# Attention inside tokens: values written to diagonal blocks, two score blocks among the value projections, and a 512-column product at each fourth position

**Profiler page.** The page is one execution under the profiler, slowest core; times in us unless marked ns, Lnnn a source line. Parts: engine busy times, 40 slices in busy tenths (PEclk is TensorE's granted clock), DMA queues, the critical chain, the costliest instruction groups (busy, mean ns, idle before and its releaser), DMA issues. The chain is left out here.

```text
span 2517.3 us, 39184 instructions
## 1 busy us (share of the span) xinstructions
PE 2370.0 (94%) x13576; PEld 2007.1 (80%) x13576; DVE 1445.7 (57%) x2894; ACT 1093.2 (43%) x2565; POOL 918.5 (36%) x954
## 2 busy tenths in 40 slices
PE   7999999999999999979999999799899979999977
PEld 5888888888888888758888888588679967888855
DVE  5666666666666666666666666532443255666654
ACT  4444444444444444455544444300234225556531
POOL 6333333333333323225343342222117525455432
PEclk9999999999999999989999999899895579999988
DMA  4111111100111110021111100110150020000011
GB/s 135 41 41 40 40 40 40 37 21 27 40 40 40 40 40 9 9 77 59 43 50 42 42 33 1 63 53 19 36 149 1 1 65 14 22 23 13 1 26 38
DMA packets 83903, 97.42 MB, mean 39 GB/s; under 512 B 9056, under 2 KB 60384, under 8 KB 83808
## 3 DMA queue, kind: packets, MB, share of 16 engines
q1 hardware_dynamic: 83808, 96.15, 12.8%
HBM read 89.84 MB, written 6.29 MB: 38 GB/s over the span
## 5 line engine op out<-in xcount | busy, mean ns | idle before, releaser
L107 PE MATMUL quad<-self_w_lo,self_hT_hi 128*128 128x512 f32 (+1 forms) x1024 | 353.2, 345 | 0.0
L109 PE MATMUL quad<-self_w_hi,self_hT_hi 128*128 128x512 f32 (+1 forms) x1024 | 346.3, 338 | 0.0
L108 PE MATMUL quad<-self_w_hi,self_hT_lo 128*128 128x512 f32 (+1 forms) x1024 | 345.8, 338 | 0.0
L392 POOL TENSOR_TENSOR self_ms<-self_ss,self_epsilon 128x4 f32<-128x4 f32 x128 | 69.0, 539 | 546.3 <-DVE self_ss L465 542.0
L108 PEld LDWEIGHTS quad<-self_w_hi,self_hT_lo 128*128 128x128 f32 x1024 | 195.0, 190 | 24.0
L107 PEld LDWEIGHTS quad<-self_w_lo,self_hT_hi 128*128 128x128 f32 x1024 | 195.1, 191 | 23.8
L109 PEld LDWEIGHTS quad<-self_w_hi,self_hT_hi 128*128 128x128 f32 x1024 | 194.7, 190 | 21.4
L543 ACT ACTIVATE self_sq<-self_tok 128x512 f32<-128x512 f32 x128 | 80.7, 631 | 291.3 <-DVE self_tok L458 291.3
L554 ACT ACTIVATE self_probs<-quad,self_nmax 128x256 f32<-128x256 f32 x256 | 121.3, 474 | 187.5 <-DVE self_nmax L474 187.5
L1522 POOL TENSOR_SCALAR latent_probs<-latent_probs,latent_rsum 128x320 f32<-128x320 f32 x128 | 137.3, 1084 | 170.0 <-DVE latent_rsum L1580 170.0
L604 PE MATMUL quad<-self_kT,self_qT 128*128 128x256 f32 x512 | 150.5, 381 | 3.6 <-ACT self_probs L554 2.8
(11 more groups left out here) (329 smaller groups left out, 6561.3 us busy)
## 6 DMA issues: line engine op xcount, KB each, us to landing
self_raw<-in_L_attn_Wq_dram SPq DMA_DIRECT2D x16, 512.0 KB, 3.9
self_raw<-in_L_attn_Wk_dram SPq DMA_DIRECT2D x16, 512.0 KB, 4.9
self_raw<-in_L_attn_Wv_dram SPq DMA_DIRECT2D x16, 512.0 KB, 5.9
self_raw_o<-in_L_attn_Wo_dram SPq DMA_DIRECT2D x16, 512.0 KB, 6.5
context_raw_q<-in_L_xattn_q_dram SPq DMA_DIRECT2D x8, 1024.0 KB, 5.5
context_raw_o<-in_L_xattn_o_dram SPq DMA_DIRECT2D x8, 1024.0 KB, 5.2
experts_raw<-in_L_experts_dram SPq DMA_DIRECT2D x8, 1024.0 KB, 5.3
latent_raw<-in_L_xattn_q_dram SPq DMA_DIRECT2D x4, 768.0 KB, 4.8
```

Source lines behind the costliest of these rows:

```text
L107: pe.matmul(out, a_hi, b_lo, start=start, stop=False)
L108: pe.matmul(out, a_lo, b_hi, start=False, stop=False)
L109: return pe.matmul(out, a_hi, b_hi, start=False, stop=stop)
```

**Old kernel.**

- median of the runs: 2522.77 us
- profiled execution: 2519.34 us, span 2517.3 us
- TensorE busy: 2370.0 us (94%), 13576 matmul records
- VectorE, ScalarE, GpSimd busy: 1445.7, 1093.2, 918.5 us
- granted TensorE clock, mean: 0.945
- scores and weighing: 1897.16 us to about 2011.8 us
- granted clock, 1865 to 1885 us / 1885 to 1890 us / 1900 to 2010 us: 1.00 / 0.72 / 0.50
- DMA share, 1865 to 1870 / 1875 to 1880 / 1880 to 1885 us: 0.61 / 0.19 / 0.02

**Reference program.**

```python
def _L1_attn_ref(hidden_states, wq, bq, wk, bk, wv, bv, wl, bl):
    B, S, E = hidden_states.shape          # 4, 256, 512
    H, D = (NUM_HEADS, HEAD_DIM)           # 32, 16
    q = (hidden_states @ wq.T + bq).reshape(B, S, H, D)
    k = (hidden_states @ wk.T + bk).reshape(B, S, H, D)
    v = (hidden_states @ wv.T + bv).reshape(B, S, H, D)
    scores = jnp.einsum('bshd,bstd->bsht', q, k) / np.sqrt(D).astype(np.float32)
    probs = jax.nn.softmax(scores, axis=-1)
    context = jnp.einsum('bsht,bstd->bshd', probs, v).reshape(B, S, E)
    return context

x = x + _L1_attn_ref(_layernorm(x, axis=-1), ...)
```

**Patch.** Values are evicted straight into `value_blocks`, now one tile for all positions, which GpSimd first fills with zeros and then with the ones of each batch's own rows; GpSimd places no values later, and the tile `values` is gone. Scores go to other PSUM banks, so blocks 0 and 1 of them are issued after value chunks 1 and 2, with the softmax of block 0 and its exponential after chunk 2. In the loop scores run two blocks ahead of the weighing. From block 2 on, the scores have a product of 128x128 by 512 columns ahead of each fourth position, and so has all weighing, in each half; its result goes to a free PSUM bank and is not read. The weights' tile stays allocated for it.

```diff
+    SCORED_AFTER = (1, 2)
+    WIDE_EVERY = 4
...
-        values = sb("values", [P, SEQ, WIDE])
         query_blocks = sb("query_blocks", [P, RING, BLOCK, B, H])
-        value_blocks = sb("value_blocks", [P, RING, QC, BLOCK, B, WIDE])
+        value_blocks = sb("value_blocks", [P, SEQ, B, WIDE])
...
-        score_of = lambda m: core.quad[:, m % 2 * QC:(m % 2 + 1) * QC, :]
+        score_of = lambda m: core.scores if m % 2 else core.turns
...
-                       values[batch * H:(batch + 1) * H, :, d])
+                       value_blocks[batch * H:(batch + 1) * H, :, batch, d])
...
-                pool.memset(values[:, :, DH:WIDE], 1.0).then_inc(ones_ready, 1)
+                pool.memset(value_blocks[:], 0.0).then_inc(blank, 1)
                 pool.wait_ge(consts_loaded, 64)
+                pool.wait_ge(blank, 1)
+                for b in range(B):
+                    ins = pool.tensor_scalar(value_blocks[:, :, b, DH], value_blocks[:, :, b, DH], own[:, 1, b:b + 1], None,
+                                             ALU.add)
+                ins.then_inc(blank, 1)
...
-                mask_queries(0)
-                mask_queries(1)
                 for m in range(BLOCKS):
-                    place_values(m)
-                    if m + RING < BLOCKS:
-                        mask_queries(m + RING)
+                    mask_queries(m)
...
+                        elif c == SCORED_AFTER[0] + 1:
+                            softmax(0)
+
+                turn(0)
+                for m in range(1, BLOCKS):
                     softmax(m)
                     turn(m)
...
+                mask_queries(0)
+                mask_queries(1)
+                act.wait_ge(blank, 2)
...
+                    if c == SCORED_AFTER[0] + 1:
+                        exponent(0)
+                exponent(1)
                 for m in range(BLOCKS):
-                    act.wait_ge(shifted_ready, m + 1)
-                    act.activation(probs[:, m % 2, :], shifted[:, m % 2, :], ACT.Exp).then_inc(probs_ready, 1)
                     if m + RING < BLOCKS:
-                        mask_queries(m + RING)
-                    if m:
-                        copy_out(m - 1)
-                copy_out(BLOCKS - 1)
+                        exponent(m + RING)
+                    copy_out(m)
...
                     for i in range(BLOCK):
+                        if m >= RING and i % WIDE_EVERY == 0:
+                            wide_product()
                         for s in range(QC):
...
+                def wide_product():
...
+                    pe.matmul(core.proj[0][:, :], w.hi[:, 0, 0:P], w.hi[:, 0, :], start=True, stop=True)
...
                         for i in range(BLOCK):
+                            if i % WIDE_EVERY == 0:
+                                wide_product()
                             last = pe.matmul(core.outp[s][0:B * WIDE, i * H:(i + 1) * H],
-                                             value_blocks[:, m % 2, s, i, :, :].rearrange("p b d -> p (b d)"),
+                                             value_blocks[:, s * HALF + m * BLOCK + i, :, :].rearrange("p b d -> p (b d)"),
...
-                scores(0)
+                norm.tensor(pe)
+                pe.wait_ge(norm.hT_ready, norm.hT_done)
+                for j in range(3):
+                    for c in range(KC):
+                        project(j, c)
+                        if j == V and c in SCORED_AFTER:
+                            scores(SCORED_AFTER.index(c))
+                pe.wait_ge(proj_free, use_of(3, 0, 0) + RING)
+                pe.wait_ge(v_moved, KC * HALVES)
                 for m in range(BLOCKS):
-                    if m + 1 < BLOCKS:
-                        scores(m + 1)
+                    if m + RING < BLOCKS:
+                        scores(m + RING)
                     weigh(m)
```

More of the change, by code:

```diff
@@ L2282, in head_attention @@
         spread = [sb(f"spread_{n}", [P, H, HALF]) for n in "qk"]
-        context = sb("context", [B * WIDE, H, SEQ])
-        values = sb("values", [P, SEQ, WIDE])
         query_blocks = sb("query_blocks", [P, RING, BLOCK, B, H])
-        value_blocks = sb("value_blocks", [P, RING, QC, BLOCK, B, WIDE])
+        value_blocks = sb("value_blocks", [P, SEQ, B, WIDE])
+        w = Pair(nc, ctx, f"{name}_w", [P, KC, D])
         with ExitStack() as until_projected:
@@ L2289, in head_attention @@
             hT = Pair(nc, until_projected, f"{name}_hT", [P, KC, T])
-            w = Pair(nc, until_projected, f"{name}_w", [P, KC, D])
             raw = early("raw", [P, KC, D])
             stage = early("stage", [P, KC, T])
+        context = sb("context", [B * WIDE, H, SEQ])
         shifted = sb("shifted", [P, RING, QC * D])
@@ L2309, in head_attention @@
         spread_loaded = [sem(f"spread_{n}_loaded") for n in "qk"]
-        ones_ready = sem("ones_ready")
+        blank = sem("blank")
         queries_act = sem("queries_act")
         queries_pool = sem("queries_pool")
-        values_placed = sem("values_placed")
         score_ready = sem("score_ready")
@@ L2434, in lower_w @@
                         .then_inc(w_ready, 1)
[L2436 to L2455, removed]
                 def softmax(m):
@@ L2473, in turn @@
                         .then_inc(probsT_ready, 1)
-                for m in range(BLOCKS):
+                norm.vector(dve, lambda i: lower_w(0, FIRST_W.index(i)) if i in FIRST_W else None)
+                dve.wait_ge(consts_loaded, 64)
+                for j in range(3):
+                    scale = float(DH) ** -0.5 if j == 0 else 1.0
+                    for c in range(KC):
+                        if j == 1:
+                            dve.wait_ge(to_dram[c], 16)
+                        for i in range(HALVES):
+                            n = use_of(j, c, i)
+                            bank = core.proj[n % 2]
+                            if n == use_of(V, 0, 0):
+                                dve.wait_ge(blank, 2)
+                            dve.wait_ge(proj_ready, n + 1)
+                            if j < V:
+                                ins = dve.tensor_scalar(stage[:, c, i * D:(i + 1) * D], bank[:, :], bias[:, j, c:c + 1],
+                                                        scale, ALU.add, ALU.mult)
+                            else:
+                                for source, own_bias, out in value_places(c, i, bank, (2, 3)):
+                                    ins = dve.tensor_scalar(out, source, own_bias, None, ALU.add)
+                            ins.then_inc(proj_free, 1)
+                        if j < V:
+                            lower_w(j + 1, c)
+                        elif c == SCORED_AFTER[0] + 1:
+                            softmax(0)
+                turn(0)
+                for m in range(1, BLOCKS):
                     softmax(m)
@@ L2522, in mask_queries, with exponent, copy_out @@
                     ins.then_inc(queries_act, 1)
+                def exponent(m):
+                    act.wait_ge(shifted_ready, m + 1)
+                    act.activation(probs[:, m % 2, :], shifted[:, m % 2, :], ACT.Exp).then_inc(probs_ready, 1)
+                    if m + RING < BLOCKS:
+                        mask_queries(m + RING)
+                def copy_out(m):
+                    for s in range(QC):
+                        act.wait_ge(out_ready, m * QC + s + 1)
+                        at = s * HALF + m * BLOCK
+                        act.copy(context[:, :, at:at + BLOCK].rearrange("p h t -> p t h"),
+                                 by_token(core.outp[s][0:B * WIDE, :])).then_inc(out_copied, 1)
+                mask_queries(0)
+                mask_queries(1)
+                act.wait_ge(blank, 2)
                 for c in range(KC):
@@ L2530, in _ @@
                         ins.then_inc(v_moved, 1)
-                    if c in (1, 2):
-                        mask_queries(c - 1)
-                def copy_out(m):
-                    for s in range(QC):
-                        act.wait_ge(out_ready, m * QC + s + 1)
-                        at = s * HALF + m * BLOCK
-                        act.copy(context[:, :, at:at + BLOCK].rearrange("p h t -> p t h"),
-                                 by_token(core.outp[s][0:B * WIDE, :])).then_inc(out_copied, 1)
+                    if c == SCORED_AFTER[0] + 1:
+                        exponent(0)
@@ L2550, in _, with project @@
             @block.tensor
             def _(pe):
[L2552 to L2567, removed]
+                def project(j, c):
+                    pe.wait_ge(w_ready, j * KC + c + 1)
+                    for i in range(HALVES):
+                        n = use_of(j, c, i)
+                        pe.wait_ge(proj_free, n + 1)
+                        if n - RING >= use_of(V, 0, 0):
+                            pe.wait_ge(v_moved, n - RING - use_of(V, 0, 0) + 1)
+                        for k in range(KC):
+                            at, them = slice(c * P, (c + 1) * P), slice(i * D, (i + 1) * D)
```

(7 more changed lines are left out.)

**Effect.** Slower: a run takes 2.0% more time than it did.

The changed kernel takes 2570.85 us (median, 2568.69 to 2573.7) against 2522.15 us before in the same session: a ratio of 1.0196, 95% interval 1.0182 to 1.0211, 48.7 us more. The forecast was 2495 us.

The account below looks back on a forecast made before the run. TensorE sets the pace: 51 us narrow, 19 us wide and a few us of waits make about 75 us from 1906 to 1981, 30 us less, 2 left for losses. Prediction 2495 us, range 2484 to 2535.

Parts of the forecast that it names:

- That one wide product in four positions would keep the clock up: In the attention loop: clock up in most of it, about 75 us, ending at 1981 us instead of 2011.8.
- The price of a wide product: Each of the 88 added 512-column products in scores and weighing takes 0.23 us at upper clock, 0.43 at lower.
- the case in which the clock stays down: In the loop: 896 narrow and 88 wide records take 138 us from 1906, kernel about 2555 us; slower: chance 0.20.
- That narrow records follow the clock: In attention on TensorE: narrow records take 112 ns at clock 0.50, some 50 to 55 ns at 1.00.
- What the early score blocks bring: Among value projections: 128 score records partly fill TensorE's eviction waits but pull the clock down; projections end at 1906 us.
- GpSimd's 60.7 us of value placing: In the attention: this GpSimd work goes away, but TensorE did not wait for it.

**Why the prediction was wrong.**

**Main cause.** The 88 products of 512 columns (wide products) that the change puts between the narrow records of scores and weighing cost about 53 us and bring nothing, because the TensorE clock does not follow them. In the loop's records the granted clock is 0.50 from beginning to end, as before, with TensorE busy 100% of the time. With these products alone left out the loop of scores and weighing is over at 2009.73 us instead of 2063.65, and the kernel takes 2515.03 us instead of 2570.85.

**That one wide product in four positions would keep the clock up: wrong, and the step that failed.** The forecast of 2495 us had the clock up in most of the loop, and it rested on two things of the old trace: streams made only of wide products had 1.00 or came back to it (0.43 us apart at 1888.79 us, 0.23 at 1892.60), and the narrow records alone had 0.50 and never came back. Nothing there showed a mixture of the two, and I took the mixture to behave like its wide part. Even started at the upper clock, with the idle time ahead of the loop filled by 18 wide products, the mixture fell to 0.50 at about 1916 us, 5.5 us into the loop, and stayed there (2567.17 us). With a wide product at each position, in a loop that began at 0.50, it stayed there as well (2732.56 us). Which mixture, if any, would lift or hold it stays open. The Trainium skill (TensorE: Matmul & The Clock Gate, "What's actually happening") says that the engine is throttled by default and that activity releases it, to 2.4 GHz from 1.2; the two levels are those of the trace. In the loop TensorE was busy 100% of the time in every stretch, and the granted clock stayed at 0.50 all the same: a full busy share in the profile did not go with the upper clock here.

**The price of a wide product: mis-sized.** I took it as 0.43 us at the lower clock, the distance between starts inside a stream of such products, and wrote 2555 us for the case in which the clock stays down. From its start to the next record it measured 0.57 us in weighing and 0.72 in scores, 0.61 on average: 88 x 0.61 = 54 us instead of 38. By this and a start 2.9 us later the loop was over at 2062.6 us instead of the 2044 of that case. The kernel took 16 us more than 2555, as the parts around the loop vary by some us. What goes beyond 0.43 us is a price of changing between narrow and wide: with the same 88 products four in a row, each took 0.47 to 0.50 us, and the kernel 2553.32 us. It lies mostly in scores. A whole block of scores took 10.27 us with its four wide products (1908.88 to 1919.15 us) and 6.97 without, 0.83 us for each; a block of weighing took 8 x 1.43 = 11.44 us with eight and 7.39 without, 0.51 us for each. The price is there at the upper clock too: 0.44 us in scores to the next record instead of the 0.22 that I had put in. By the 1.46 us that four positions of scores took there, the scores in the loop would have needed 24 x 1.46 = 35 us, an estimate, where the forecast had 24 x (0.22 + 16 x 0.057) = 27. A row of the profile bears on how the price comes about: behind a wide product in scores the first narrow weight load starts only with its matmul, 0.73 us after the wide one's own load.

```profile
1911.42 0.29 PEld L2585 LDWEIGHTS quad<-heads_w_hi 128*128 128x128 f32 x1
1912.15 1.15 PEld L2577 LDWEIGHTS turns<-heads_spread_k,heads_query_blocks 64*128 64x128 f32 x10 [0.44 <-issue]
...
1920.53 0.33 PEld L2585 LDWEIGHTS quad<-heads_w_hi 128*128 128x128 f32 x1
1920.74 0.23 PEld L2595 LDWEIGHTS outp<-heads_probsT,heads_value_blocks 128*68 128x68 f32 x1
```

In weighing one narrow load does start early, at 1920.74, 0.14 us into the wide product. The Trainium skill (the same page, "Step-by-step: what each phase is for") says that TensorE pulls weight loads ahead of running matmuls where row groups don't conflict or the load goes to the background weight buffer. The trace agrees for weighing. In scores, whose stationary operand has 64 rows and not 128, the first narrow load starts only where its matmul does (1912.15 us), when the wide product is all but over. That this difference in rows is the reason was not tried.

**That narrow records follow the clock: right.** Score records took 0.055 us at 1.00 (55 in 3.0 us) and 0.109 us at 0.50. Only in the mixture were they dearer, 1.02 / 16 = 0.064 us at 1.00.

**What the early score blocks bring: right in kind, 3 us too good.** I put the start of the loop at 1906 us and it was 1908.88. The narrow records did pull the clock down, as forecast: behind the first early block, from 1887.4 to 1890.4 us, the products of the projection stood 0.43 us apart, and then 0.23. One part was missed: ScalarE now makes the first two query blocks, 4.58 us, ahead of the value evictions instead of between them, so that the second value chunk waited 2.58 us for a bank (0.41 before), and the clock was down from about 1877 to 1880.5 us. The last evictions still left TensorE idle for 3.55 us ahead of the loop. ScalarE and TensorE of the kernel after:

```profile
1868.68 4.58 ACT L2515 ACTIVATE heads_query_blocks<-heads_spread_q,heads_own 128x512 f32<-128x512 f32 x4
1873.16 5.72 ACT L2539 ACTIVATE heads_value_blocks<-quad,heads_bias 32x256 f32<-32x256 f32 x8
```

```profile
1876.13 0.47 PE L107 MATMUL quad<-heads_hT_lo,heads_w_hi 128*128 128x512 f32 x1 [2.58 <-ACT heads_value_blocks L2539]
```

In all, moving scores among projections and evicting values straight to their diagonal blocks is worth 3.0 us by the point where the loop ends (2009.73 against 2012.73 us with the wide products left out). The two were not tried one by one. GpSimd's 60.7 us of value placing were worth nothing in themselves: TensorE had no idle time in the loop before or after.

**What to carry to other kernels.**

Padding work meant to lift the TensorE clock must be tried in the very mixture it will run in, at both levels of the clock, before its saving is counted: that a stream of wide products holds 1.00 says nothing of wide products between narrow ones. Count what the padding costs if the clock doesn't answer, and take its price from a place where the two kinds of matmul alternate, not from inside a stream. When several changes come in one, take the doubtful one out alone: here the rest was 3 us to the good, and hidden under 53 us of loss.

**What the runs showed of the hardware that was not expected.**

- A loop in which a 512-column product stands ahead of every position ran for 317 us, from 1907.09 us on, with TensorE busy all the time and the granted clock at 0.50.
- Alternating narrow fp32 matmuls with 512-column ones costs more than the columns: to the next record 0.57 us (weighing) and 0.72 us (scores) a product when alone, 0.47 and 0.50 in rows of four, 0.43 in a stream, all at the lower clock.
- The clock between a stage's end and the next can differ between kernels that run the same work there: 1.00 against 0.74 in one stretch of 20 us of the next stage, and 499 to 508 us from the end of the loop to the end of the kernel. Even the runs of the kernel before lie between 2515.07 and 2524.5 us. Differences of some us at the end of such a program need the stage's own times beside the total.
